# Criss-cross attention on eight cores: the last four row groups in another order, and unread transposes in TensorE's waits

### Which function is being tuned?

```python
# x: (4, 512, 128, 128) float32; Wq, Wk: (64, 512); Wv: (512, 512)
q = jnp.einsum('oc,bchw->bohw', Wq, x) + bq[None, :, None, None]
k = jnp.einsum('oc,bchw->bohw', Wk, x) + bk[None, :, None, None]
v = jnp.einsum('oc,bchw->bohw', Wv, x) + bv[None, :, None, None]
energy_H = jnp.einsum('bchw,bciw->bhwi', q, k)
energy_H = jnp.where(diag, -jnp.inf, energy_H)
energy_W = jnp.einsum('bchw,bchj->bhwj', q, k)
attn = jax.nn.softmax(jnp.concatenate([energy_H, energy_W], axis=-1), axis=-1)
attn_H, attn_W = (attn[..., :h], attn[..., h:])
out = jnp.einsum('bciw,bhwi->bchw', v, attn_H)
out = out + jnp.einsum('bchj,bhwj->bchw', v, attn_W)
return gamma[0] * out + x
```

### What was edited?

The software pipeline of the first stage ends four groups earlier, and the last four groups are written out. Their steps come in another order: row sums are cut into pairs and put between the transposes of exponentials and the energies, the energies of the first column group come ahead of the row sums of the last row group, and those of the second column group come behind the first two column sums instead of ahead of them. VectorE makes the last row's two copies into `qk_own` that GpSimd made. ScalarE copies the row sums of the last two groups and the row totals (VectorE did). The last two groups load all four of their lines (2 and 1 before); their five transposed lines fall away. Sums of four groups instead of two go from SBUF to SBUF, and the stores of these four groups come after that. TensorE makes 34 transposes of the identity before the first weights are waited for, and 12 and 8 around the transposes of the first column group's exponentials; nobody reads them. Weights and columns are loaded and split at other steps, and three small constants come with other arrays or already spread over the partitions.

```diff
 NC = WH // LINES
 TILE = LINES * C
 GP = LINES * P
-LOADED = (1, 1, 2, 1) + (2, 1) * ((H // LINES - 4) // 2)
+LOADED = (1, 1, 2, 1) + (2, 1) * 13 + (4, 4)
 LOADED_TO = [sum(LOADED[:g]) for g in range(H // LINES + 1)]
 PAIRS = LINES // 2
 OWN = LINES * WH
...
 O_RING = 4
 PAD = 1024
 AHEAD = 7
-WV_AT = NR - 7
-COLS_AT = NR - 6
-WV_SPLIT = NR - 4
-LATE = 2
+WV_AT = NR - 8
+WV_SPLIT = NR - 6
+FIRST_COLS_AT = NR - 6
+LATE = 4
+START_BUSY = 34
 NATIVE = 5
 MASK = -(2.0 ** 127)
 SMALL = 6
+SMALLS = 3
 def wait(engine, sem, count):
...
             load_lines(row(2))
             load_x(row(5))
             load_x(row(6))
...
                     load_x(row(g + AHEAD))
...
-                    sp.dma_start(gbv[:, :], b_v.to_broadcast([P, C])).then_inc(b_in, 16)
-                if COLS_AT <= g < COLS_AT + C_RING:
-                    load_cols(group(NR + g - COLS_AT))
+                if g == WV_AT + 1:
+                    sp.dma_start(gbv[:, :], b_v).then_inc(b_in, 16)
+                if g == FIRST_COLS_AT:
+                    load_cols(group(NR))
                 if row(g + 3):
                     load_lines(row(g + 3))
-                if g == NR - LATE:
-                    load_early_sums(c0)
-                if g >= NR - LATE:
-                    late_sums(row(g))
                 store_sums(row(g))
+            load_lines(row(NR - 1))
+            load_cols(group(NR + 1))
+            late_sums(row(NR - 4), range(1))
+            load_early_sums(c0)
+            late_sums(row(NR - 4), range(1, 2))
+            late_sums(row(NR - 3))
+            late_sums(row(NR - 2))
+            late_sums(row(NR - 1))
+            store_sums(row(NR - 4))
+            store_sums(row(NR - 3))
+            store_sums(row(NR - 2))
+            store_sums(row(NR - 1))
+            load_cols(group(NR + 2))
             tile_done(last_in_slot(sums_slot(group(NR + 1))))
             for slot in range(O_RING):
...
                 pool.wait_ge(lower_kept, 2 * (g.n + 1))
                 if g.n == 0:
                     pool.wait_ge(const_ok, 4)
-                new = qk_row[:, g.s, :].rearrange("p (m n) -> p m n", n=P)[:, :, 0:WH]
-                new = new.rearrange("p (k s) (w b) -> p b k s w", k=2, b=2)
-                own = qk_own[:, :, :].rearrange("p k (w s h) -> p h k s w", s=2, h=H // 2)
-                for pair in range(PAIRS):
+                new, own = new_of(g), own_lines()
+                for pair in range(PAIRS if g.n < NR - 1 else 1):
                     for odd in range(2):
                         wait(pool, own_ok, g.n * 4 + pair * 2 + odd)
...
                 nc.gpsimd.tensor_tensor(wv_lo[:, ck, :], xb[:, ck, :], f32(wv_hi[:, ck, :]),
                                         ALU.subtract).then_inc(wv_split, 1)
+            def own_kept(g):
+                pool.wait_ge(own_ok, (g + 1) * 4)
+            c0 = group(NR)
             for g in range(NR):
                 if g + 2 >= NATIVE and row(g + 2):
                     wait(pool, own_ok, g * 4)
                     own_low(row(g + 2))
                 keep_own(row(g))
-            pool.wait_ge(own_ok, NR * 4)
-            for ck in range(CK):
-                wv_low(ck)
-            c0 = group(NR)
-            for r in range(LINES):
+                if g == NR - 4:
+                    own_kept(g)
+                    wv_low(0)
+                    wv_low(1)
+                if g == NR - 3:
+                    own_kept(g)
+                    wv_low(2)
+                if g == NR - 2:
+                    own_kept(g)
+                    wv_low(3)
+                    xc_low(c0, 0)
+            pool.wait_ge(own_ok, NR * 4 - 2)
+            for r in range(1, LINES):
                 xc_low(c0, r)
             pool.wait_ge(gbv_ok, 1)
...
+            def keep_last_sums(g, pair):
+                act.wait_ge(sums_stored[g.n % O_RING], g.n // O_RING * 32)
+                act.wait_ge(z_mm, g.line(2 * pair + 2))
+                nc.scalar.activation(sums_out(g, pair), ps_z[pair][:, :], ACT.Copy).then_inc(zw_ok, 1)
+            def keep_row_sums():
+                act.wait_ge(stat_mm, 1)
+                for half in range(2):
+                    rows = slice(half * (H // 2), (half + 1) * (H // 2))
+                    nc.scalar.activation(row_sum_t[rows, :], ps_t[1][0:H // 2, half * WH:(half + 1) * WH],
+                                         ACT.Copy).then_inc(stat_sum_ok, 1)
+            def turn_even(g, first=0, past=LINES):
+                for r in g.turned_lines()[first:past]:
+                    if g.turned(r) % 2 == 0:
+                        keep_turned(g, r)
+            c0 = group(NR)
             act.wait_ge(w_in, 16)
-            nc.scalar.activation(wqk_hi[:, :, :], wqk[:, :, :], ACT.Copy).then_inc(wsplit, 1)
-            for g in range(-3, NR):
-                keep, weigh, turn = row(g + 2), group(g + 1), row(g + 3)
+            nc.scalar.activation(wqk_hi[:, :, :], wqk, ACT.Copy).then_inc(wsplit, 1)
+            for g in range(-3, NR - 4):
+                keep, weigh, turn = row(g + 2), row(g + 1), row(g + 3)
                 if keep:
                     keep_lower(keep)
                 if weigh:
                     exps(weigh)
-                if g == NR - 1:
-                    row_factor(weigh)
-                if weigh:
                     pt_high(weigh)
-                for r in turn.turned_lines() if turn else ():
-                    if turn.turned(r) % 2 == 0:
-                        keep_turned(turn, r)
+                turn_even(turn)
                 if g + 5 >= NATIVE and row(g + 5):
                     own_high(row(g + 5))
                 if WV_SPLIT <= g < WV_SPLIT + 2:
                     wv_high(2 * (g - WV_SPLIT))
                     wv_high(2 * (g - WV_SPLIT) + 1)
-                if WV_SPLIT + 1 <= g < WV_SPLIT + 3:
-                    xc_high(group(NR), 2 * (g - WV_SPLIT - 1))
-                    xc_high(group(NR), 2 * (g - WV_SPLIT - 1) + 1)
-            c0 = group(NR)
+            xc_high(c0, 0)
+            xc_high(c0, 1)
+            keep_lower(row(NR - 2))
+            exps(row(NR - 3))
+            pt_high(row(NR - 3))
+            xc_high(c0, 2)
+            xc_high(c0, 3)
+            keep_lower(row(NR - 1))
+            exps(row(NR - 2))
+            pt_high(row(NR - 2))
+            exps(row(NR - 1))
+            pt_high(row(NR - 1))
+            act.wait_ge(zw_ok, (NR - 2) * PAIRS)
+            for pair in range(PAIRS):
+                keep_last_sums(row(NR - 2), pair)
+            keep_row_sums()
+            for pair in range(PAIRS):
+                keep_last_sums(row(NR - 1), pair)
+            exps(c0)
+            row_factor(c0)
+            pt_high(c0)
             zt_high(c0, 0)
             for u in range(NR, NR + NC):
...
                                                scalar=scale[:, c.s, r:r + 1], in1=xb[:, r, :],
                                                op0=ALU.mult, op1=ALU.add).then_inc(y_ok, 1)
-            for g in range(-3, NR):
-                now, keep, weigh, turn = row(g), row(g + 2), group(g + 1), row(g + 3)
-                if g == NR - 1:
-                    dve.wait_ge(stat_mm, 1)
-                    for half in range(2):
-                        rows = slice(half * (H // 2), (half + 1) * (H // 2))
-                        nc.vector.tensor_copy(row_top_t[rows, :],
-                                              ps_t[0][0:H // 2, half * WH:(half + 1) * WH]).then_inc(stat_ok, 1)
-                        nc.vector.tensor_copy(row_sum_t[rows, :],
-                                              ps_t[0][0:H // 2, P + half * WH:P + (half + 1) * WH]).then_inc(stat_ok, 1)
+            def keep_row_tops():
+                dve.wait_ge(stat_mm, 1)
+                for half in range(2):
+                    rows = slice(half * (H // 2), (half + 1) * (H // 2))
+                    nc.vector.tensor_copy(row_top_t[rows, :],
+                                          ps_t[0][0:H // 2, half * WH:(half + 1) * WH]).then_inc(stat_top_ok, 1)
+            def turn_odd(g, first=0, past=LINES):
+                for r in g.turned_lines()[first:past]:
+                    if g.turned(r) % 2 == 1:
+                        keep_turned(g, r)
+            c0 = group(NR)
+            for g in range(-3, NR - 4):
+                now, keep, weigh, turn = row(g), row(g + 2), row(g + 1), row(g + 3)
                 if weigh:
                     top_energy(weigh)
-                if g == NR - 1:
-                    dve.wait_ge(stat_ok, 4)
-                    joint_top(weigh)
-                    row_below(weigh)
                 if keep:
                     keep_upper(keep)
                 if now:
                     keep_sums(now, 0)
                     keep_sums(now, 1)
-                for r in turn.turned_lines() if turn else ():
-                    if turn.turned(r) % 2 == 1:
-                        keep_turned(turn, r)
-                if g == WV_SPLIT:
+                turn_odd(turn)
```

(144 more changed lines are left out.)

### Where does the old version spend its time?

One profiled execution on the slowest core, in us unless ns is written; L12 is line 12 of the kernel. 1 busy time (PEld: TensorE's weight loads), 2 busy tenths in 40 slices (PEclk: granted clock), 3 DMA queues, 4 the chain that ended last, 5 costly groups with the idle time before them and its releaser, 6 DMA issues.

```text
span 502.9 us, 11237 instructions; the slowest of 8 cores (499.6 to 502.9 us)
## 1 busy us (share of the span) xinstructions
PE 475.1 (94%) x3186; PEld 363.1 (72%) x3186; DVE 312.4 (62%) x622; ACT 222.6 (44%) x586; POOL 282.7 (56%) x295
## 2 busy tenths in 40 slices
PE   2999999999999999868999999999999999999997
PEld 1866666666666666526888888878888878888885
DVE  0355555555555555557677768676867686767773
ACT  1355656565655555544244424433443344334410
POOL 1236666666666666393665476547645764566470
PEclk9999999999999999978999999999999999999999
DMA  7999999999999998963286558655855585568222
GB/s 197 325 353 303 311 303 324 316 310 315 326 313 315 307 310 297 319 187 129 84 252 180 155 169 250 171 155 178 252 160 160 182 252 142 173 190 239 96 84 85
DMA packets 26769, 115.29 MB, mean 229 GB/s; under 512 B 3262, under 2 KB 3262, under 8 KB 16606
## 3 DMA queue, kind: packets, MB, share of 16 engines
q1 hardware_dynamic: 26710, 114.57, 73.3%
HBM read 80.94 MB, written 33.55 MB: 228 GB/s over the span
## 4 chain that ended last, share of the span: by engine, by line
PE 85%; ACT 7%; issue 5%; DMA 1%; DVE 1%; ACTq 0%; SPq 0%; DVEq 0%
PE ps_y L971 12%; PE ps_y L973 12%; PE ps_y L972 12%; PE ps_t L927 7%; PE ps_z L919 6%; PE ps_t L961 6%; PE ps_p L905 4%; PE ps_y L840 4%; PE ps_z L944 3%; PE ps_z L946 3%; PE ps_z L945 3%; ACT probs L524 3%; PE ps_y L859 3%; PE ps_y L858 3%; PE ps_y L860 3%
## 5 line engine op out<-in xcount | busy, mean ns | idle before, releaser
L451 POOL TENSOR_TENSOR x_lo<-tiles,x_hi 128x512 fp32r<-128x512 f32 x64 | 82.5, 1291 | 106.1 <-ACT x_hi L549 106.1
L971 PE MATMUL ps_y<-wv_hi,t_hi 128*128 128x512 f32 x256 | 105.9, 414 | 0.6 <-DVE t_lo L717 0.6
L559 ACT ACTIVATE t_hi<-ps_t 128x512 fp32r<-128x512 f32 x64 | 38.1, 595 | 147.9 <-PE ps_t L961 147.8
L973 PE MATMUL ps_y<-wv_hi,t_lo 128*128 128x512 f32 x256 | 100.5, 392 | 0.0
L972 PE MATMUL ps_y<-wv_lo,t_hi 128*128 128x512 f32 x256 | 99.8, 390 | 0.0
L445 POOL TENSOR_TENSOR t_lo<-tiles,t_hi 128x1024 fp32r<-128x1024 f32 x27 | 63.8, 2363 | 55.0 <-ACT t_hi L495 55.0
L457 POOL TENSOR_TENSOR xb<-tiles,gbv 128x512 f32<-128x512 f32 x64 | 82.5, 1290 | 1.2 <-DVE ost L747 1.2
L747 DVE SCALAR_TENSOR_TENSOR ost<-ps_y,scale,xb 128x512 f32<-128x512 f32 x64 | 48.0, 750 | 45.3 <-PE ps_y L973 43.8
L439 POOL COPY qk_own<-qk_row 64x128 f32<-64x128 f32 x128 | 52.1, 407 | 41.9 <-DVE qk_row L635 29.5
L712 DVE COPY row_lines<-ps_t 128x512 f32<-128x512 f32 x40 | 27.7, 692 | 68.5 <-PE ps_t L927 68.5
L919 PE MATMUL ps_z<-row_lines,joined 128*64 128x512 f32 x256 | 63.7, 619 | 0.0
(11 more groups left out here) (73 smaller groups left out, 819.9 us busy)
## 6 DMA issues: line engine op xcount, KB each, us to landing
tiles<-x_rows SPq DMA_DIRECT2D x31, 1024.0 KB, 9.9
row_sums<-ost SPq DMA_DIRECT2D x64, 256.0 KB, 7.1
tiles<-x_cols SPq DMA_DIRECT2D x16, 1024.0 KB, 9.4
tiles<-row_sums SPq DMA_DIRECT2D x15, 1024.0 KB, 7.9
out<-ost SPq DMA_DIRECT2D x15, 1024.0 KB, 6.1
row_lines<-x_lines SPq DMA_DIRECT2D x15, 512.0 KB, 11.0
row_lines<-x_lines SPq DMA_DIRECT2D x17, 256.0 KB, 10.4
tiles<-x_rows SPq DMA_DIRECT2D x4, 256.0 KB, 7.8
```

Source lines behind the costliest of these rows:

```text
L451: nc.gpsimd.tensor_tensor(x_lo[:, r, :], x_col(c, r), f32(x_hi[:, r, :]), ALU.subtract).then_inc(xcl_ok, 1)
L971: nc.tensor.matmul(bank, t_hi[:, r, l], wv_hi[:, ck, :], start=ck == 0, stop=False)
L973: last = nc.tensor.matmul(bank, t_lo[:, r, l], wv_hi[:, ck, :], start=False, stop=ck == CK - 1)
```

### How long did it take before?

| | before |
|---|---|
| median of 3 runs | 507.31 us (505.1 to 507.5) |
| profiled execution | 504.45 us, span of the slowest core 502.9 us |
| TensorE busy | 475.1 us, 94% |
| VectorE, ScalarE, GpSimd busy | 312.4, 222.6, 282.7 us |
| granted clock, mean | 0.990 |
| DMA, 40 to 220 us | 96% of the 16 engines' time, 309 GB/s |
| DMA, 265 to 500 us | 58%, 173 GB/s |
| load of 1,024 KB of row sums | 7.9 us from issue to landing |
| store of 256 KB of row sums | 7.1 us from issue to landing |
| chain that ended last | PE 85%, ACT 7%, issue 5% |

### What was expected?

The prediction took TensorE to bound both stages and summed 2.5 (start) + 5 (passage) + 1.2 (clock) - 1.2 (stores, then load) = 7.5 us saved, so 499.8 us, range 495 to 504.

### What happened to the run time?

The edit hardly moved the run time (-0.35%).

The changed kernel takes 504.43 us (median) against 506.06 us for the kernel before in the same rounds: ratio 0.9965, 95% interval 0.9951 to 0.9978. It is 1.6 us faster where 7.5 us were forecast.

A forecast was written before the change was run, and what follows sets the result against it.

The forecast's parts named there:

- 2.5 for the start: Ahead of the first projections: 34 transposes while x is on its way avoid the slow cold pace, counted as 2.5 us saved.
- 5 for the passage from rows to columns: Between the stages: column energies ahead of the last row sums let the first column sum start 5 us earlier.
- 1.2 for the clock: At 228 to 230 us, where the granted clock was 0.50: the unread transposes keep it up, for 1.2 us saved.
- the change acts on the start and on the passage: Whole kernel: the change acts on the start and the passage from rows to columns; no term for column-stage matmul pace.
- The five lines of x that are loaded instead of transposed: Last row groups: 20 transposes fewer on TensorE, 2.2 us, of which 1 us is counted, included in the passage's 5 us.
- Stores, then the load of sums: Second column group: its sums load only after four groups' stores have landed, so the join may wait, 1.2 us lost.

### Why was the prediction wrong?

The kernel became 1.6 us faster (0.35%), not 7.5 us. Two causes hold back the rest. The larger is that most of the lead did not reach the column stage on the slowest core: 8.7 us were forecast up to there (2.5 for the start, 5 for the passage from rows to columns, 1.2 for the clock) and 3.2 us came. The rest went mostly into waits behind transfers that landed late there, and into a drop of the clock after the longest of them; with the longest wait removed the slowest core came 2.0 us earlier. The smaller is that the column stage itself became 2.7 us longer where 1.2 us were forecast for another reason, and 2.0 us of that are a 32-byte shift of its weights in SBUF.

**A step that failed: "the change acts on the start and on the passage".** It left the column stage out of the sum, though it is over half of the time. The merged array of weights and constants is 12 bytes longer, and what lies behind it in SBUF starts 32 bytes further on. The matmuls of the column stage, none of which the diff touches, then start every 232.9 ns instead of every 229.2 ns, and the stage grew from 264.9 to 267.6 us on every core. With that merge alone, in the kernel before, the interval was 233.0 ns and the stage 266.9 us; with the value weights of the changed kernel back on a multiple of 128 bytes and the identity back in its place the interval was 229.1 ns and the stage 265.5 us, on a chip where the shift left in gave 233.0 ns and 267.1 to 267.3 us on seven cores. So 2.0 to 2.1 us are the shift, shown from both sides; the other 0.6 to 0.7 us come with the changed kernel's order and traffic and stay unexplained. The time with the merge alone grew by 0.13% only (at most 0.27%, 1.4 us), but the mean over all its cores grew by 1.6 us: the slowest core of an execution stood out less. The Trainium skill (TensorE: Matmul & The Clock Gate, "Wait — 56ns, not 53.3ns?") gives 215.7 ns from start to start for warm back-to-back matmuls of 512 columns; the traces show 229 to 233 ns here, where each matmul also gets a new stationary operand.

**"In the passage ... the first column sum should start 5 us earlier".** This is the larger miss. The mechanism was right and is seen where nothing else came late: from the middle of the row stage (the maxima of the 14th group, at 100 to 103 us) to the first projection with Wv the three cores on which the first column tile was in time took 125.1 to 125.2 us, where it had been 129.3 to 131.0 us. Core 4 reached that projection 7.7 us earlier (225.6 instead of 233.3 us), against 8.7 us forecast for start, passage and clock together; but the kernel before had its quick cores too, and from fastest core to fastest core it was 5.2 us (225.2 instead of 230.4 us), on the average core 4.7 us. On the slowest core it was 3.2 us (230.7 instead of 233.9 us), with 130.0 us from the middle of the row stage on instead of 130.6 us, so nearly nothing of the passage; and the slowest core is the time. There the first column tile took 17.6 us to land; ScalarE, which works its list in order, sat 3.3 us ahead of splitting it, and TensorE waited 4.2 us for the exponentials behind it, where those three cores waited 1.1 us. The forecast looked at the order of TensorE's work alone and not at ScalarE's. The changed kernel splits this tile two row groups earlier: ScalarE got to it at 199 to 205 us, where it had been 212 to 214 us and the tile had long landed. The Trainium skill states that the queues of ScalarE and VectorE are strict first in, first out (the same page, "Architectural detail: the array is 16× 32×32, not 1× 128×128"); the trace agrees, with the exponentials 0.8 us of work that starts only at 206.4 us. With the splits put behind those exponentials the wait was 1.1 us and the slowest core 2.0 us earlier, yet the time fell only from a ratio of 0.9965 to 0.9956, with overlapping intervals, as other transfers came late on some cores. The four cores with the latest column tile were those whose other loads had landed late all through the row stage (13.4 to 14.6 us for x_rows, against 11.2 to 12.4 us on the others). What makes transfers late on some cores and on one chip and not on others is open.

**"I count 2.5 us" for the start,** where 34 unread transposes run before x has landed. As a local price it was right: the eight projection matmuls took 1.73 instead of 3.29 us and the work was 2.5 us ahead behind them on the slowest core. That the slow pace is the cold clock is not seen in the rows, where the granted clock of the first 20 us is 1.00 with and without the transposes. As a term of the time it was nothing that can be measured: without the 34 transposes the ratio was 0.9972 instead of 0.9965, with overlapping intervals, and the slowest core reached the column stage 0.8 us earlier, not later. On the average core 1.2 us of it stayed (500.2 instead of 501.4 us). The prediction named the reason itself, a row stage with its DMA 96% busy that "may not keep the lead", and then counted the lead in full measure.

**The clock, 1.2 us,** which the unread transposes ahead of the column stage should keep up. Right in the stretch that was named: the granted clock was 1.00 at 226 to 230 us where it had been 0.50. No run leaves out the twenty unread transposes there, so how much of it is theirs and how much the other order's is not shown. On the slowest core part of it was given back, since the clock was 0.56 and 0.58 from 208 to 212 us, behind the 4.2 us wait; the three cores without that wait were at 1.00 there.

**The five lines of x that are loaded instead of transposed, 1 us within the passage.** Under-counted, if anything: with them transposed again the kernel reached the column stage 1.9 us later, at 227.3 to 229.3 instead of 225.4 to 227.4 us on the same chip, from one execution of each; perhaps 0.4 us of that is the 32-byte shift, which was in the one and not in the other (the merge alone moved the start of the column stage from 232.8 to 233.2 us on average).

**Stores, then the load of sums, 1.2 us lost:** the second column group's sums are loaded only behind the last stores. The wait came, 2.8 us on VectorE for the second column group's sums on the slowest core, but TensorE did not wait behind it. With ScalarE's splits later the same chain (6.1 us of store, 7.1 us of load) cost TensorE 1.7 us on one core: it is the next limit once the first is gone.

Added up for the slowest cores of the two profiled executions: 3.2 us early at the column stage, 2.7 us lost in it, and the 0.5 us left are used up by its end, as both took 504.4 us. The medians differ by 1.6 us because the profiled execution of the kernel before (504.45 us) was that much quicker than its median (506.06 us).

### What carries over to other kernels?

Look at what a diff does to the addresses behind the array that it resizes, above all for tensors that feed a long stage of back-to-back matmuls, and compare the start-to-start interval of matmuls that the diff does not touch: 1.6% on them was 2.0 us here, more than the whole gain. Where the metric is the slowest of eight cores, look at the mean over the cores as well: it shows gains and losses that the scatter of the slowest one hides. Where a pass over cores or executions scatters, read the undisturbed core for the mechanism and the slowest one for the time. An engine that waits for a late transfer holds up all that stands behind it in its list, so put the consumer of a transfer behind the work that others wait for, and count a lead as a gain only where no transfer bounds the stage between it and the end.

### What did the runs show of the hardware?

- The interval of 512-column fp32r matmuls depended on where the operands start in SBUF: 229.2 ns with the split value weights, here the streaming operand, on a multiple of 128 bytes, 230.1 ns at 64 bytes past one, 232.9 ns at 32 bytes past one, on all cores. In the last case the identity too had moved by 32 bytes. The column sums with `x_hi` slowed as well (389 to 395 ns each, in the 64-byte case too), though neither of their operands had moved; why is open.
- Transposes of the identity that nobody reads quickened the work that followed: eight projection matmuls took 1.73 us on every core behind 34 of them, and 1.73 to 3.04 us without them. The granted clock does not show it: it is 1.00 in all stretches of the first 20 us in both.
- With the DMA engines almost always busy, a 1,024 KB load landed after 8.6 to 10.5 us in the kernel before and 11.2 to 14.6 us in the changed one (medians of x_rows by core), at nearly the same rate (313 to 319 GB/s from 40 to 185 us).
